# Leaving out 44 identity turns ahead of the first turned xn

**Trace summary.** One profiled execution on the slowest core, in us unless ns is written; L12 is line 12 of the kernel. 1 busy time (PEld: TensorE's weight loads), 2 busy tenths in 40 slices (PEclk: granted clock), 3 DMA queues, 4 the chain that ended last, 5 costly groups with the idle time before them and its releaser, 6 DMA issues.

```text
span 398.8 us, 8313 instructions
## 1 busy us (share of the span) xinstructions
PE 387.8 (97%) x2998; PEld 354.2 (89%) x2998; DVE 335.4 (84%) x832; ACT 289.1 (73%) x641; POOL 310.3 (78%) x332
## 2 busy tenths in 40 slices
PE   8899989999999999999999999999999999999896
PEld 7577979899898989989898998989899898988896
DVE  5989978889888788988988898797889878687976
ACT  3797597795959778695977869597786959676431
POOL 2597479788896978889697888969788896946572
PEclk9999999999999999999999999999999999999999
DMA  7710110505023050502305050220505020200123
GB/s 264 215 44 3 58 49 0 213 2 202 11 90 122 2 210 2 208 5 107 107 1 213 2 210 2 105 107 2 211 2 210 2 107 2 99 9 35 71 92 120
DMA packets 6680, 35.07 MB, mean 88 GB/s; under 512 B 944, under 2 KB 2160, under 8 KB 2800
## 3 DMA queue, kind: packets, MB, share of 16 engines
q1 hardware_dynamic: 6640, 34.54, 23.5%
HBM read 17.76 MB, written 16.78 MB: 87 GB/s over the span
## 4 chain that ended last, share of the span: by engine, by line
PE 86%; DVE 8%; ACT 1%; DMA 1%; issue 1%; POOL 1%; ACTq 0%; SPq 0%
PE acc L1181 44%; PE acc L1170 19%; PE stage L1128 13%; PE logit L1232 4%; PE spread L1258 4%; DVE ln_stats L766 2%; PE logit L1128 2%; DMA x_tok<-in_L_attn_x_dram 1%; DVE u_ch L848 1%; DVE x1t_lo L707 1%; DVE xt_lo L707 1%; DVE x L891 1%; DVE w_sq L826 1%; ACT x1t_hi L494 0%; PE spread L1128 0%
## 5 line engine op out<-in xcount | busy, mean ns | idle before, releaser
L361 POOL TENSOR_TENSOR x<-x,z_scaled 128x512 f32<-128x512 f32 x60 | 76.9, 1295 | 15.6 <-ACT z_scaled L544 15.6
L348 POOL TENSOR_TENSOR u_lo<-u_ch,u_hi 128x1024 fp32r<-128x1024 f32 x29 | 69.8, 2406 | 7.3 <-ACT u_hi L520 7.3
L353 POOL TENSOR_TENSOR x_tok<-x_tok,bias 128x2048 f32<-128x2048 f32 x16 | 73.8, 4618 | 0.0
L494 ACT ACTIVATE x1t_hi<-stage 128x1024 fp32r<-128x1024 f32 (+1 forms) x32 | 32.0, 1001 | 32.2 <-PE stage L1128 32.2
L891 DVE TENSOR_TENSOR x<-x_tok,acc 128x512 f32<-128x512 f32 x64 | 42.2, 677 | 15.6 <-PE acc L1181 15.3
L379 POOL TENSOR_TENSOR ln_rstd<-ln_var,neg_half 128x8 f32<-128x8 f32 (+1 forms) x35 | 52.7, 1505 | 2.7
L1181 PE MATMUL acc<-wf_hi,x1t_hi 128*128 128x256 f32 x252 | 53.7, 295 | 1.1 <-DVE x1t_lo L707 1.0
L1181 PE MATMUL acc<-wo_hi,u_hi 128*128 128x256 f32 x256 | 54.0, 292 | 0.3 <-issue 0.3
L1181 PE MATMUL acc<-wo_hi,u_lo 128*128 128x256 f32 x256 | 51.5, 283 | 0.0
L576 ACT ACTIVATE xn<-x_tok,ln_rstd 128x256 f32<-128x256 f32 x116 | 49.6, 508 | 2.6 <-POOL ln_rstd L379 2.5
L1181 PE MATMUL acc<-wo_lo,u_hi 128*128 128x256 f32 x256 | 51.5, 282 | 0.0
(11 more groups left out here) (130 smaller groups left out, 910.0 us busy)
## 6 DMA issues: line engine op xcount, KB each, us to landing
x_tok<-in_L_attn_x_dram SPq DMA_DIRECT2D x15, 1024.0 KB, 5.7
out_dram<-x SPq DMA_DIRECT2D x15, 1024.0 KB, 4.2
x_tok<-in_L_attn_x_dram SPq DMA_DIRECT2D x2, 512.0 KB, 5.2
out_dram<-x SPq DMA_DIRECT2D x3, 256.0 KB, 2.5
raw_q<-in_L_attn_W_qkv_dram SPq DMA_DIRECT2D x1, 256.0 KB, 5.2
raw_f<-in_L_ffn_weight_dram SPq DMA_DIRECT2D x1, 256.0 KB, 5.8
raw_o<-in_L_attn_W_out_dram SPq DMA_DIRECT2D x1, 256.0 KB, 6.1
out_dram<-x SPq DMA_DIRECT2D x2, 128.0 KB, 2.7
```

The costliest lines, as they stand in the source:

```text
L348: nc.gpsimd.tensor_tensor(u_lo[:, c], u_ch[:, c], u_hi[:, c].bitcast(F32), ALU.subtract).then_inc(u_lo_ready, 1)
L353: nc.gpsimd.tensor_tensor(x_tok[:, slot], x_tok[:, slot], bias[:].unsqueeze(1).to_broadcast([P, TILES, D]), ALU.add).then_inc(biased, 1)
L361: nc.gpsimd.tensor_tensor(x1[:, q, pair], x1[:, q, pair], z_scaled[:, pair], ALU.add).then_inc(out_ready, 1)
```

**Timings so far.**

| what | value |
|---|---|
| median of 3 runs | 400.35 us (400.28 to 400.36) |
| the profiled execution's own time | 400.58 us |
| span of its trace | 398.8 us |
| PE busy | 387.8 us, 97% of the span, 2998 matmuls |
| VectorE (DVE) busy | 335.4 us, 84% |
| ScalarE (ACT) busy | 289.1 us, 73% |
| GpSimd (POOL) busy | 310.3 us, 78% |
| granted TensorE clock, mean over the span | 1.000 |
| chain that ended last | PE 86%, DVE 8%, ACT 1%, DMA 1% |

**Task.**

```python
def _L0_attn_ref(x, W_qkv, temp, W_out, b_out):
    w = (x @ W_qkv.T).reshape(B, N, h, d).transpose(0, 2, 1, 3)      # h = 16, d = 16
    norm = jnp.sqrt(jnp.sum(w * w, axis=-2, keepdims=True))
    w_normed = w / jnp.maximum(norm, 1e-12)
    logits = jnp.sum(w_normed * w_normed, axis=-1) * temp[None, :, :]
    Pi = jax.nn.softmax(logits, axis=1)
    Pi_n = Pi / (jnp.sum(Pi, axis=-1, keepdims=True) + 1e-08)
    dots = jnp.einsum('bhn,bhnd->bhd', Pi_n, w * w)[:, :, None, :]
    out = -(w * Pi[..., None]) / (1.0 + dots)
    return out.transpose(0, 2, 1, 3).reshape(B, N, D) @ W_out.T + b_out

def _L0_ffn_ref(x, weight, disha):                                   # r = 64
    pooled = x.reshape(*x.shape[:-1], x.shape[-1] // r, r).sum(axis=-2)
    return jnp.einsum('bsd,od->bso', x, weight) + pooled @ disha

x = L0_attn_x
x = x + _L0_attn_ref(_layernorm(x), ...)
x = x + _L0_ffn_ref(_layernorm(x), ...)
```

**Modification.** The 34 turns at the head of PE's program and the 10 behind the turns of disha are left out. All else stays.

```diff
-    WARM, WARM_AGAIN = 34, 10
...
             pe.wait_ge(consts_ready, 1)
-            for n in range(WARM):
-                transpose(spread[:, n % HT * P:(n % HT + 1) * P], ident[:])
             pe.wait_ge(q_centred, CH)
             weight_t(acc[:, 2], raw_q)
             pe.wait_ge(d_loaded, 16)
...
             ins.then_inc(disha_t, 1)
 
-            for n in range(WARM_AGAIN):
-                transpose(acc[:, 1, n % HT * P:(n % HT + 1) * P], ident[:])
             pe.wait_ge(first_xn, 1)
             stage_xn(0, 0, xt_lo_ready, 0)
             project_w(0, 0)
```

**Estimate beforehand.** PE's turns of the first xn and VectorE work behind them bound the opening, mostly PE from 18.45 us. Delays of 0.8, 0.9 and 0.3 us, less 0.4 hidden, gave about 1.6 us: 401.9 us, range 400.6 to 403.8.

**Effect.** Run time stayed within half a per cent, up by 0.40%.

| what | before | after |
|---|---|---|
| median | 400.35 us (400.26 to 400.39, 7 runs) | 402.04 us (401.35 to 402.44, 7 runs) |
| ratio of the means | | 1.0040, 95% interval 1.0031 to 1.0050 |
| the profiled execution's own time | 400.58 us | 402.04 us |
| span of its trace | 398.8 us | 400.2 us |
| PE busy | 387.8 us | 383.1 us |

A forecast was written before the change was run, and what follows sets the result against it.

The forecast's parts named there:

- The early turns run slow and later ones fast: PE's opening: first seven of 34 turns at 251 ns each, later ten at 131 ns, read as two clock levels.
- The ten turns hold PE: Before the first stage of xn: they hold PE until 10.16 us, xn complete at 10.05; stage starts 0.15 us earlier without them.
- The first stage costs about 0.9 us more: First eight turns of xn: about 2.0 us instead of 1.06, ending near 12.05 us, some 0.8 us late.
- The slow products add 0.3 us and the second stage 0.9: PE's products ahead of the second stage cost about 0.3 us more, the second stage of turns another 0.9 us.
- VectorE's statistics hide 0.4 us: VectorE's statistics ending at 17.27 us were to hide some 0.4 us of the second stage's and products' delay.
- 1.6 us late at 18.45: Summed delay where PE takes over the chain of waits; PE, nearly fully busy, was expected to carry it to the end.
- The strongest way to the other side: Counter-case: PE reaches full pace within the weights' turns, giving 400.2 us; chance of a time within 0.2%: 0.18.
- the way to 404 us: Slower case: PE stays slow beyond 20 us, giving near 404 us; chance of slower by over 0.2%: 0.75.

**Why the prediction was right, and which steps missed.**

The prediction was 401.9 us, in a range of 400.6 to 403.8, and the kernel takes 402.04 us. The main cause is the one that it named: without the early turns PE does the first real work at its lower clock level (1.94 us instead of 1.06 for the first eight turns of xn, 1.91 instead of 1.09 for the next eight), and the opening runs 1.5 us late. Five filler turns put into an idle gap of PE instead, with none of the 44 put back, brought PE to its full pace at 13.7 us instead of 18.1 and the time to 400.96 us; that shows the pace as the cause of most of the loss. That the sum came out so near, 1.48 us late against the 1.6 forecast, is in part luck: a stage that began earlier than said took 0.31 us off it, and products and hiding that were mis-sized put 0.25 us back.

- *The early turns run slow and later ones fast, so the removed turns only bought pace.* Right. It was inferred from 251 ns a turn against 131, under a clock printed as full. A run with the 34 put back and the 10 left out bears it out: the granted clock fell to 0.50 there, and the pair of products took 1.19 us, the time of that pair after the change, against 0.70 us at 1.00. The Trainium skill, "TensorE: Matmul & The Clock Gate", section "What's actually happening", says that the slow clock is PE's default state and activity releases it; the traces agree: the first turns of PE are the slow ones (251 ns each before, 235 ns with 12 turns at the head), and the two levels granted are 0.50 and 1.00.
- *The ten turns hold PE, so the first stage starts 0.15 us earlier without them.* Wrong. The stage starts 0.14 us behind the end of ScalarE's part of xn after the change (9.81 against 9.67 us) and 0.15 us behind it before (10.20 against 10.05); with the 34 alone, where PE idled ahead of it, it is 0.13 us (10.14 against 10.01). So the step from xn to the stage has the same length with and without the ten, and they cost nothing there. The stage did start 0.39 us earlier, but 0.34 us of that are the first half of x, which was there at 5.28 us instead of 5.62.
- *The first stage costs about 0.9 us more.* Right: 1.94 us against 1.06. As it began earlier, its end and VectorE's low part of xt moved by only 0.49 us (12.84 against 12.35), where 0.8 was said.
- *The slow products add 0.3 us and the second stage 0.9.* The products were under-sized: PE reached the second stage 0.94 us late, of which the late end of the first stage explains 0.49, so they and the wait around them cost 0.45. The stage took 0.82 us more.
- *VectorE's statistics hide 0.4 us.* Nearly: ScalarE's copy of the second half starts 1.76 us late, VectorE's low part of it 1.46 us late, so 0.30 us were hidden.
- *1.6 us late at 18.45, where PE takes over and carries it to the end.* Right in the delay: 1.48 us there, 1.50 us at the first logit strips, 1.43 us at VectorE's last instruction. Nothing in the 370 us behind them wins it back. The path was another one for a while: from 18.66 to 23.91 us the chain of waits runs through VectorE, and PE takes over only at the logit strips.
- *The strongest way to the other side, full pace within the weights' turns.* It did not occur: PE was slow until about 18 us, with the full set of turns taken away. Nor did it stay slow beyond 20 us, the way to 404 us.

What the ten turns do beside the 34 was seen only in the run without them: the 34 bring the clock up, and the ten fill the wait for the first xn. Without the ten the mean granted clock was 0.991 to 0.995 in six of ten executions, and in the traced one of them it fell after the first stage. The median was 400.73 us, 0.33 us above the kernel before beside it (ratio 1.0009, interval 1.0000 to 1.0019).

**What to carry to other kernels.**

Filler work on PE at the start paid here because the first real work of PE lies on the critical path and PE would come to it at its lower clock. Its place is an idle gap right ahead of work that matters: 34 turns ahead of the weights' turns gave 400.73 us, five in the gap behind the first stage 400.96 us, none 402.04 us. A count that stops too early bought nothing (12 turns followed by 3.2 us of idle: 402.65 us). One that starts too late stands in the way: ten slow turns ahead of the stage held it back by 1.44 us and won 0.69 us at the logit strips, little of which is left in the time (401.76 us). Judge PE's pace in an opening by the time of one known instruction, not by the clock row alone, and look at whether the gaps behind the filler let the clock fall again.

**What the runs showed of the hardware that was not expected.**

The granted clock is printed as 1.00 through the opening in every trace of this case in which PE demonstrably runs at its lower pace (1.94 us for the eight turns of xn against 1.06); a lower clock stands only where it fell after it had once been up (0.50 from 12 to 15 us, with the 34 turns alone). The Trainium skill, "TensorE: Matmul & The Clock Gate", section "Seeing it yourself", warns not to trust the single recorded clock events fully; the traces agree, by the 1.94 us under a printed 1.00.

With the 34 turns alone the clock fell although PE, once it had begun, had not been idle for more than 1.28 us at a time: that stretch, eight turns (1.06 us), and the first 0.6 us of a second idle stretch lie ahead of the fall.

The first half of x came in earlier where few turns or none stood at the head: VectorE's statistics start at 5.14 to 5.28 us in the four traces with none or 12 of them, and at 5.60 and 5.62 us in the two with 34. With one trace a kernel this may be chance, and its cause stays open.

The time also spreads more without the turns: 1.1 us over 7 runs of the change against 0.13 us over 7 runs of before, and 0.59 us over the 20 runs of before beside the other kernels. A clock that rises at a varying moment would do that, and so would last stores that take longer in some executions, as in two of the six traces (with 12 turns at the head and with the ten alone: 4.5 and 4.7 us from the start of VectorE's last instruction to the end of the span, against 3.6 us). Neither is shown, as only one execution of each was traced.
